# Attention kernel: context product in half-pair bursts, tiles taken by query half, softmax division moved to the context

## What was changed

Tiles of a pair are taken by query half: queries 0 to 255 of both heads, then 256 to 511. The context product of a pair is issued in two bursts of eight matmuls (steps 1 and 5 of the next pair), between the score product and the transposition, where it was four quarters of four matmuls behind the transposition. The probabilities stay undivided: the per-tile scaling and reciprocal on VectorE go, and once a pair the eight reciprocals are taken together, spread over the head columns, transposed by TensorE, copied to SBUF by ScalarE and multiplied in where VectorE copied the context before. The turned tile is the one of three steps ago instead of four, and the ring of probability tiles has four places instead of eight. VectorE alone now copies the values out of PSUM; queries are projected two pairs ahead, and two of the eight value projections of an entry a phase early. Before each row minimum a one-column memset is added. The loading of experts is cut at 10 instead of 16 of 31. Removed lines are shown only where they say most.

```diff
+PAIR = 2 * QT
+HALF = PAIR // 2
+RING = 4
+TURN_LAG = 3
...
+        probs = part_of_arena(0, RING).rearrange("p (r s) -> p r s", r=RING)
+        spread = part_of_arena(RING, 1).rearrange("p (t a d) -> p t a d", t=QT, a=2)
+        v = [part_of_arena(first, QT).rearrange("p (t d) -> p t d", t=QT) for first in (8, 24)]
+        pT = part_of_arena(16, 2 * QT).rearrange("p (g a t q) -> p g a t q", g=2, a=2, t=QT)
...
+        V_PLAN = (((7, 4), 0, 0, 0), ((7, 7), 1, 1, 0), ((0, 4), 0, 2, 0), ((0, 7), 1, 3, 0),
+                  ((1, 4), 0, 0, 1), ((2, 4), 0, 1, 1), ((3, 4), 0, 2, 1), ((4, 4), 0, 3, 1))
+        V_COUNT, V_BEFORE = len(V_PLAN), 2
+        def values_by(hp, k, next_values):
+            return V_BEFORE + sum(V_PLAN[j][0] <= (hp, k) for j in range(0 if next_values else V_BEFORE, V_COUNT))
...
+        def where(m):
+            return m // 2 % 2, m % PAIR // HALF * 2 + m % 2
...
             def context(p, parity):
...
+                dve.wait_ge(attended, cnt(2 * (p + 1)))
                 dve.wait_ge(mixed, cnt(p - 1))
-                w.tensor_copy(ctxT[:, parity, :], ctx_bank[:, :]).then_inc(ctx_ready, 1)
...
-            def normalise(n, m):
...
-                w.tensor_scalar(tile, tile, rsum[:, slot:slot + 1], None, ALU.mult).then_inc(normed, 1)
...
-                w.reciprocal(rsum[:, slot:slot + 1], psums[:, slot:slot + 1]).then_inc(inverted, 1)
...
+            def invert(p, parity):
+                dve.wait_ge(exped, cnt(PAIR * (p + 1)))
+                w.reciprocal(rsum[:, parity, :, :], psums[:, parity, :, :]).then_inc(inverted, 1)
+            def spread_out(p, parity):
+                dve.wait_ge(inverted, cnt(p + 1))
+                dve.wait_ge(shares_turned, cnt(p))
+                w.tensor_copy(spread, rsum[:, parity, :, :].unsqueeze(3).broadcast_to([P, QT, 2, DH])).then_inc(spread_ready, 1)
...
             def attend(i, early, first, last):
+                next_values = not last and not (early and not first)
                 for m in range(SCORES):
...
+                    hp, k, n, (a, qt) = m // PAIR, m % PAIR, SCORES * i + m, where(m)
+                    p, u, parity = HP * i + hp, 2 * hp + a, hp % 2
+                    follows, pair_after = hp > 0 or not first, hp < HP - 1 or not last
                     dve.wait_ge(scored, cnt(n + 1))
-                    dve.wait_ge(turned, cnt(n - 2 * QT + 1))
...
+                    dve.wait_ge(turned, cnt(n - RING + 1))
+                    w.memset(zmin[:, (k + 4) % PAIR:(k + 4) % PAIR + 1], 0.0)
+                    w.tensor_tensor_reduce(out=probs[:, m % RING, :], in0=score_bank[m % 2][:, :],
                                            in1=strip[:, u, (QT - 1 - qt) * P:(QT - 1 - qt) * P + S], scale=1.0, scalar=3.0e38,
...
-                        normalise(n - 2, (m - 2) % SCORES)
...
+                                           op0=ALU.add, op1=ALU.min, accum_out=zmin[:, k:k + 1]).then_inc(shifted, 1)
+                    if m == 0 and not first:
+                        copy_values(i, 1)
+                    for j in range(V_BEFORE, V_COUNT):
+                        if V_PLAN[j][0] == divmod(m - 1, PAIR):
+                            copy_values(i, j)
+                    if m == SCORES - 3 and next_values:
+                        copy_values(i + 1, 0)
+                    if m == TOKENS_AT + 1 and not last:
+                        low_tokens(i + 1)
+                    if k == 0 and follows:
+                        invert(p - 1, 1 - parity)
+                        spread_out(p - 1, 1 - parity)
+                    if k == 1 and pair_after and follows:
+                        low_queries(p + 1, 1 - parity)
+                    if k in (2, 3) and pair_after and follows:
+                        double_queries(p + 1, 1 - parity, k - 2)
+                    if k == 5 and pair_after:
+                        for b in range(2):
+                            low_keys(p + 1, 1 - parity, b)
+                    if k == 7 and follows:
+                        context(p - 1, 1 - parity)
+                    if not first and m == PAIR + 1:
                         sum_output(i - 1)
...
+                    if not first and m == PAIR + 4:
                         finish(i - 1, early)
...
             def gather_turned(i, m):
...
+                half, n, (a, qt) = m // HALF, SCORES * i + m, where(m)
+                act.wait_ge(turned, cnt(n + 1))
+                if m % HALF == 0:
+                    act.wait_ge(attended, cnt(2 * HP * i + half - 1))
+                a_.copy(pT[:, half % 2, a, :, m % 2 * P:(m % 2 + 1) * P],
+                        turn_bank[m % 2][:, :].rearrange("p (k q) -> p k q", k=QT)).then_inc(pT_ready, 1)
+            def copy_shares(p):
+                act.wait_ge(shares_turned, cnt(p + 1))
+                act.wait_ge(ctx_ready, cnt(p))
+                a_.copy(shares[:, :], proj_bank[0][:, :]).then_inc(shares_ready, 1)
...
                     act.wait_ge(shifted, cnt(n + 1))
...
+                    tile = probs[:, m % RING, :]
+                    a_.activation(tile, tile, ACT.Exp, bias=zmin[:, k:k + 1], scale=-1.0,
+                                  accum_out=psums[:, parity, qt, a:a + 1]).then_inc(exped, 1)
+                    if m >= TURN_LAG:
+                        gather_turned(i, m - TURN_LAG)
                     elif not first:
...
+                        gather_turned(i - 1, SCORES + m - TURN_LAG)
+                    if k == 2 and follows:
+                        copy_shares(p - 1)
+                    if k in (3, 4) and (hp < HP - 1 or not last):
+                        high_keys(p + 1, 1 - parity, k - 3)
+                    if k == 6 and (hp < HP - 2 or not last):
+                        high_queries(p + 2)
...
             def turn_probs(i, m):
...
                 n = SCORES * i + m
...
+                pe.wait_ge(exped, cnt(n + 1))
                 pe.wait_ge(pT_ready, cnt(n - 1))
                 for kt in range(QT):
...
+                    last = T.transpose(turn_bank[m % 2][:, kt * P:(kt + 1) * P], probs[:, m % RING, kt * P:(kt + 1) * P], mirror[:, :])
                 last.then_inc(turned, 1)
...
+            def turn_shares(p, queries):
+                pe.wait_ge(spread_ready, cnt(p + 1))
+                pe.wait_ge(q_low_ready, cnt(queries))
+                for t in range(QT):
+                    last = T.transpose(proj_bank[0][:, t * P:(t + 1) * P], spread[:, t, :, :].rearrange("p a d -> p (a d)"), mirror[:, :])
+                last.then_inc(shares_turned, 1)
+            def attend_half(i, hp, part):
+                p = HP * i + hp
+                pe.wait_ge(pT_ready, cnt(PAIR * p + HALF * (part + 1)))
+                if part == 0:
                     pe.wait_ge(ctx_ready, cnt(p))
+                    pe.wait_ge(v_ready, cnt(V_COUNT * i + (4 if hp < HP // 2 else V_COUNT)))
                 rows = slice(part * S // 2, (part + 1) * S // 2)
...
+                for kt in range(QT):
+                    for a in range(2):
+                        h = 2 * hp + a
+                        last = T.matmul(ctx_bank[half_of(a), rows], v[h * 2 // H][:, kt, h % (H // 2) * DH:(h % (H // 2) + 1) * DH], pT[:, part, a, kt, :],
                                         start=kt == 0, stop=kt == QT - 1)
...
+                last.then_inc(attended, 1)
...
+                    if k in (0, 2):
+                        pe.wait_ge(q_ready, cnt(2 * p + a + 1))
+                        pe.wait_ge(k_ready, cnt(2 * p + a + 1))
                     pe.wait_ge(shifted, cnt(n - 1))
...
+                    rows = slice(qt * P, (qt + 1) * P)
+                    T.matmul(score_bank[m % 2][:, :], q_high[:, parity, a, rows], keys[:, parity, a, :], start=True, stop=False)
+                    T.matmul(score_bank[m % 2][:, :], q_low[:, parity, a, rows], keys[:, parity, a, :], start=False, stop=True).then_inc(scored, 1)
+                    if k in (1, 5) and follows:
+                        attend_half(i if hp > 0 else i - 1, (hp - 1) % HP, k // 4)
+                    if m >= TURN_LAG:
+                        turn_probs(i, m - TURN_LAG)
                     elif not first:
...
+                        turn_probs(i - 1, SCORES + m - TURN_LAG)
+                    if k == 0 and (hp > 1 or not first):
+                        mix(i if hp > 1 else i - 1, (hp - 2) % HP)
+                    if k == 2 and follows:
+                        turn_shares(p - 1, p + (2 if pair_after else 1))
+                    if not first and m == PAIR + 3:
+                        turn_output(i - 1)
+                    if k == 3 and pair_after:
+                        pe.wait_ge(v_ready, cnt(V_COUNT * i + values_by(hp, k, False)))
+                        project_keys(p + 1, (hp + 1) % HP)
+                    if not last and m == TOKENS_AT:
+                        turn_tokens(i + 1)
+                    for j in range(V_BEFORE, V_COUNT):
+                        if V_PLAN[j][0] == (hp, k):
```

(145 more changed lines are left out.)

175 lines of the change are left out of this document (49 added, 126 removed).

## The computation

```python
xn = layernorm(x)
q, k, v = (xn @ Wq, xn @ Wk, xn @ Wv)            # B=8, S=512, H=16 heads of 64
scores = einsum('bqhd,bkhd->bhqk', q, k) / 8 + position_bias
probs = softmax(scores, axis=-1)
attn = einsum('bhqk,bkhd->bqhd', probs, v).reshape(B, S, 1024) @ Wo
shared = gelu(xn @ ws1 + bs1) @ ws2 + bs2
aff = softmax(xn @ Wr + br); vals, idx = top_k(aff, 3)
routed = sum over the chosen experts e of vals_e * (gelu(xn @ We1[e] + Be1[e]) @ We2[e] + Be2[e])
out = x + attn + (shared + routed + xn)
```

## The kernel as it stood

| what | value |
|---|---|
| time, median of 3 (lowest to highest) | 1233.66 us (1232.77 to 1233.87) |
| the profiled execution: own time, span | 1231.91 us, 1230.4 us |
| TensorE busy (PE) | 1133.9 us, 92% |
| TensorE weight load (PEld) | 756.0 us, 61% |
| VectorE busy (DVE) | 1089.3 us, 89% |
| ScalarE busy (ACT) | 854.2 us, 69% |
| GpSimd busy (POOL) | 326.0 us, 26% |
| chain that ended last, by engine | PE 63%, DVE 18%, issue 8%, ACT 4% |
| chain, costliest lines | L961 16%, L948 15%, L997 10%, L998 7%, L505 4% |

### Profiler output for the unedited kernel

One profiled execution on the slowest core, in us unless ns is written; L12 is line 12 of the kernel. 1 busy time (PEld: TensorE's weight loads), 2 busy tenths in 40 slices (PEclk: granted clock), 3 DMA queues, 4 the chain that ended last, 5 costly groups with the idle time before them and its releaser, 6 DMA issues.

```text
span 1230.4 us, 24167 instructions
## 1 busy us (share of the span) xinstructions
PE 1133.9 (92%) x6713; PEld 756.0 (61%) x6713; DVE 1089.3 (89%) x3107; ACT 854.2 (69%) x1971; POOL 326.0 (26%) x356
## 2 busy tenths in 40 slices
PE   4728999999979988999999999999999999999998
PEld 2425666666658965556666666666666666666664
DVE  7898999999945579999999899998999899999995
ACT  1527777777746676677777776777777767776775
POOL 1321656643001147780150007000610042002000
PEclk9869999999999999999999999999999999999999
DMA  5936111211057731110110001000200010000000
GB/s 163 319 130 242 51 52 49 65 46 52 1 190 207 212 104 48 48 49 9 29 43 2 2 19 52 1 1 1 60 11 1 1 52 20 0 1 21 1 2 9
DMA packets 68074, 72.70 MB, mean 59 GB/s; under 512 B 6466, under 2 KB 55905, under 8 KB 67713
## 3 DMA queue, kind: packets, MB, share of 16 engines
q1 hardware_dynamic: 39392, 38.10, 9.6%
q0 software_dynamic: 8224, 19.41, 5.1%
q10 hardware_dynamic: 20352, 14.04, 3.5%
HBM read 41.60 MB, written 29.93 MB: 58 GB/s over the span
## 4 chain that ended last, share of the span: by engine, by line
PE 63%; DVE 18%; issue 8%; ACT 4%; DVEq 3%; DMA 1%; SPq 1%; ACTq 0%; POOL 0%
PE bank L961 16%; PE bank L948 15%; PE bank L997 10%; PE bank L998 7%; DVE arena L505 4%; PE bank L972 3%; PE bank L920 2%; PE bank L922 2%; DVEq L708 2%; PE bank L921 2%; ACT arena L767 2%; DVE keys L492 2%; ACT arena L750 1%; DVE q_low L478 1%; DVE q_high L486 1%
## 5 line engine op out<-in xcount | busy, mean ns | idle before, releaser
L767 ACT ACTIVATE arena<-arena,zmin 128x512 f32<-128x512 f32 x512 | 370.0, 723 | 264.2 <-DVE zmin L550 262.1
L550 DVE CUSTOM_DVE_ANT_0 arena<-bank,strip 128x512 f32<-128x512 f32 x512 | 345.6, 675 | 4.6 <-issue 2.1
L948 PE MATMUL bank<-mirror,arena 128*128 128x128 f32 x2048 | 311.4, 275 | 24.2 <-ACT arena L750 11.0
L948 PEld LDWEIGHTS bank<-mirror,arena 128*128 128x128 f32 x2048 | 242.0, 140 | 131.5 <-issue 67.6
L750 ACT COPY arena<-bank 128x512 f32<-128x512 f32 x512 | 291.4, 570 | 2.5 <-PE bank L948 1.2
L961 PE MATMUL bank<-arena 128*64 128x256 f32 x2048 | 277.1, 392 | 0.0
L505 DVE TENSOR_SCALAR arena<-arena,rsum 128x512 f32<-128x512 f32 x512 | 273.7, 535 | 0.1
L997 PE MATMUL bank<-keys,q_high 128*128 128x512 f32 x512 | 256.8, 502 | 6.2 <-DVE zmin L550 6.1
L998 PE MATMUL bank<-keys,q_low 128*128 128x512 f32 x512 | 202.3, 395 | 0.0
L961 PEld LDWEIGHTS bank<-arena 128*64 128x64 f32 x2048 | 124.9, 136 | 82.5 <-issue 42.7
L997 PEld LDWEIGHTS bank<-keys,q_high 128*128 128x128 f32 x512 | 96.6, 189 | 120.8 <-issue 93.0
(11 more groups left out here) (177 smaller groups left out, 1221.1 us busy)
## 6 DMA issues: line engine op xcount, KB each, us to landing
expert_slots<-picked SPq DMA_DIRECT2D x16, 512.0 KB, 5.1
picked<-expert_slots SPq DMA_DIRECT2D x32, 256.0 KB, 2.9
expert_outputs<-arena ACTq DMA_DIRECT2D x32, 256.0 KB, 3.2
strip<-bias_by_position SPq DMA_DIRECT2D x16, 448.0 KB, 6.3
xr<-normalised POOLq DMA_DIRECT2D x16, 256.0 KB, 3.3
arena<-in_expert_rows_dram ACTq DMA_DIRECT2D x1, 2056.0 KB, 10.2
arena<-_attn_hidden_states_dram SPq DMA_DIRECT2D x8, 256.0 KB, 4.3
normalised<-arena SPq DMA_DIRECT2D x2, 1024.0 KB, 5.8
```

Source lines behind the costliest of these rows:

```text
L550: w.tensor_tensor_reduce(out=probs[:, u % 2, qt, :], in0=score_bank[qt % 2][:, :], in1=strip[:, u, (QT - 1 - qt) * P:(QT - 1 - qt) * P + S ...
L767: a_.activation(tile, tile, ACT.Exp, bias=zmin[:, m % 8:m % 8 + 1], scale=-1.0, accum_out=psums[:, m % 8:m % 8 + 1]).then_inc(exped, 1)
L948: last = T.transpose(turn_bank[qt % 2][:, kt * P:(kt + 1) * P], probs[:, u % 2, qt, kt * P:(kt + 1) * P], mirror[:, :])
```

## Measured

Change in run time: -2.7%.

| | before | after |
|---|---|---|
| median (lowest to highest), 4 runs each | 1233.22 us (1230.98 to 1233.87) | 1199.82 us (1197.84 to 1200.64) |
| ratio, 95% interval | | 0.973 (0.9712 to 0.9748) |
| span of the profiled execution | 1230.4 us | 1197.8 us |

The change makes the kernel 33.4 us faster. The forecast was 1192 us, 1165 to 1225.

A forecast was written before the change was run, and what follows sets the result against it. TensorE was taken to set attention's pace, VectorE close behind. From 1233.7 us, 23 less for TensorE's net shorter path, 22 less for its idle and restarts, 5 more for early work: 1194, rounded down to 1192 us, range 1165 to 1225.

The forecast's parts named there:

- VectorE's relief: In attention, TensorE's idle and slower restarts, about 1 us a pair, shrink by about a third: 0.35 us, 22 us in all.
- The bound: In attention TensorE sets the pace, busy 194.15 of 200 us, with VectorE close behind at 186.39.
- VectorE's share: VectorE loses 52.7 + 15.6 us in 200, gets about a third back; its share falls from 93% to near 80%.
- The shorter TensorE list: Context product in two half bursts instead of four quarters: 4.84 us a pair becomes 4.04, saving 0.8 us.
- The moved division: Turned reciprocals add four transpositions a pair on TensorE, 0.44 us.
- The work ahead of attention: Two early projections and value copies ahead of each attention stage cost some 5 us.
- The way to slower: ScalarE idles during bursts, can't catch up; TensorE waits 0.25 us twice a pair, 32 us: about 1248 us; slower given 0.13.

## Looking back

### Why the time fell by 33 us, and where the prediction was right and wrong

The kernel became 33.4 us faster (1233.2 to 1199.8 us, ratio 0.973). The main cause is VectorE's relief together with the merged context product; neither brought anything by itself. On the chip of the experiments the old kernel took 1235.1 us. Leaving out VectorE's division of every probability tile brought it to 1188.2 us, 47 us less, with TensorE's list of products unchanged: that is where the time lay. But the new kernel moves the division instead of dropping it, and with its context product put back into four quarters it took 1237.7 us: moving the division, with what else changed along with it (tile order, lag, ring, value copies, early work), cost all that the relief gave. Half-pair bursts put alone into the old kernel made it 8 us slower (1243.3 us). Only with both is there a gain: merging the bursts was worth 38 us in the new kernel (1237.7 to 1199.8 us; 35 us by the two kernels' ratios to the old one). How much of the 33 us belongs to either one depends on which is counted first.

- The bound. The prediction said that TensorE sets the pace with VectorE close behind (194 and 186 of 200 us busy). For the old kernel this is half right. Taking work from VectorE alone brought 47 us, and shortening TensorE's list alone brought nothing (1243.3 us, with TensorE's busy time down 25 us and 39% of the chain on VectorE). VectorE's waits interrupted TensorE, and the idle time shows only part of it: without the division TensorE's busy time fell from 1133.9 to 1108.3 us with the same list, so 26 of the 47 us had counted as busy. Once VectorE was at 147 of 200 us, TensorE was busy 199.87 of 200 and 78% of the chain lay on it: then it is the bound. With the bursts merged as well it is so no longer: TensorE is busy 194.28 of 200 us, and 27% of the chain lies on it.
- **VectorE's relief was put at less than half its size.** The prediction put TensorE's own idle and slower restarts at about 1 us a pair of tiles, and let a third of it go, 22 us. The run without the division gave back 47 us over 64 pairs, 0.73 us a pair. The third was taken from no row, and the 1 us is somewhat high: it comes from a pair of 16.5 us, read in a stretch that holds two turns of the loop over batch entries, where the loop's 32 pairs took 514.3 us, 16.07 us each. The working of VectorE's share slips too: 68.3 us of 200 gone and a third of it back leave it near 70%, not near 80%. It came to 77%, as about 45% came back: 356 us of divisions and reciprocals went, and VectorE's busy time fell by 197 us.
- **The shorter TensorE list was put too high.** The prediction counted 0.8 us a pair, 51 us, from a context quarter's 1.01 us and the first score product, 0.43 us behind a quarter and 0.23 us elsewhere. The pieces came out as forecast: a burst takes 1.88 us (1.87 forecast) and the transposition behind it 0.59 us. The worth did not: putting the quarters back behind the transposition in the new kernel cost 38 us, and merging them in the old kernel without its division gained 18 us. So the term was too large by 13 to 33 us. Away from the loop's turns a pair became 0.64 us shorter in the new kernel and 0.45 us in the other, where more of the shorter list turned into idle time of TensorE (0.00 to 0.21 us a pair, against 0.06 to 0.11 us). What TensorE waits for there was not tried, and the kernels differ in tile order, lag and value copies too. Part of the gain goes at the loop's turn, see the last point.
- The moved division. Four added transpositions a pair at 0.44 us, 28 us, were forecast, and the chain shows them at 0.44 us. The new kernel is 30 us slower than the old one with half bursts and no division at all (1199.8 and 1169.8 us); with the context product in quarters in both, the difference is 49.5 us (1237.7 and 1188.2 us). Both hold the later start and other differences too, and the transpositions weren't taken out by themselves, so their 28 us stay an estimate from the chain. Away from the loop's turns the two differences are 0.31 and 0.50 us a pair, 20 and 32 us over 64 pairs.
- The work ahead of attention was put at 5 us. The first score product comes 7.0 us later and the one behind the experts 5.6 us later, 12.6 us in all. The new kernel projects queries and two value tiles there (the queries ahead of the first stage only), with no score tiles beside them, and TensorE waits between these products: 2.40 and 0.83 us at the first start, 2.15 us for VectorE's copy of the values behind the experts. Behind the experts the granted clock then fell to 0.50, and the score products began at 0.43 us each; before, it stayed at 1.00. These projections are missing from later steps, so the net price is less than 12.6 us; it wasn't measured.
- The way to slower was that ScalarE, idle during the bursts, would keep TensorE waiting. In the new kernel's 200 us between 700 and 900 us TensorE's matmuls waited for ScalarE 0.7 us in all, and its weight loads 6.4 us, nearly all of it covered by matmuls still running. It didn't happen.
- Unforeseen was the loop's turn. In the new kernel TensorE is idle there for 2.27, 1.87 and 1.86 us at three turns, and behind the first two its clock was granted at 0.50, the lower of its two levels, 1.2 for 2.4 GHz; behind the third it stayed at 1.00. At the second, the chain's pieces were about 1.6 us longer in sum than elsewhere. The two pairs around a turn took 35.7, 35.3 and 33.7 us, against 31.5 us where one entry follows another without a turn, 10 us in all; in the kernel before it was 7 us (33.9, 33.7 and 33.7 us against 31.5 us). So the turns took back some 3 us, not a main cause. The Trainium skill, page "TensorE: Matmul & The Clock Gate", section "Part 1: The HAM clock gate", says that an idle array falls to 1.2 GHz and comes back to 2.4 GHz when busy; the trace agrees with both levels (0.50, then 1.00).

The sum landed near the measured time partly by luck, because errors cancelled. Along one route of the runs, leaving out the division gave 47 us (22 forecast), merging the bursts behind it 18 us (51 forecast), and moving the division, with the later starts and all other differences, cost 30 us (28 + 5 forecast). The first error is 25 us one way, the second 33 us the other, the third 3 us.

### What to carry to other kernels

Where two engines are both over 90% busy, the one that names the chain isn't the only bound. Take the whole difference between the measured period, averaged over whole rounds of the loop, and the sum of the leading engine's pieces as what the second engine's relief may give at most, and check it by leaving that work out: here a pair in the loop fell from 16.07 to 15.35 us, and TensorE was left hardly idle. Shortening the leading engine's list pays only when the second is relieved; alone it gave nothing here. Relief has to be priced with what replaces the work: moved instead of dropped, the division gave back nothing until the bursts were merged. Price work put ahead of a pipelined stage with the waits between its parts, and look at the clock it leaves behind.

### What the runs showed of the hardware

- Between products of one kind TensorE's chain runs at 0.23 us for a 512-column fp32r matmul; behind an fp32 context product the next one takes 0.43 us, with VectorE busy 186 or 147 of 200 us, and four transpositions take 0.59 for 0.44 us.
- With the half bursts put into the old kernel, three loop turns left TensorE idle for 3.7 to 4.0 us, and the granted clock fell to 0.50 or 0.52 behind each; in the kernel before the change a turn at 836 us with scattered short work (1.43 and 1.32 of 2.00 us busy) kept a clock of 1.00.
- A memset of one column ahead of each row minimum kept VectorE busy for 59 ns each, 30.2 us in all. The kernel without them wasn't run, so what they cost in time isn't shown.
- With the same list of products, TensorE's recorded busy time was 1133.9 us while it had to wait for VectorE and 1108.3 us without: a busy share of 92% held waits that came back as time once VectorE was relieved.
